# A selective-scan stage in one tower kernel: its inputs made chunk by chunk, the first rows spread by DMA, h kept in DRAM

**Profile.** How to read it: one execution, slowest core, us unless ns; L and a number is a source line. 1 busy time by engine, 2 the same in 40 slices (tenths; PEclk the granted TensorE clock), 3 DMA queues, 4 the chain that set the end, 5 groups by cost and what they waited for, 6 DMA issues and landing times. The chain is left out here.

```text
span 1604.7 us, 30629 instructions
## 1 busy us (share of the span) xinstructions
PE 1158.2 (72%) x6884; PEld 714.0 (44%) x6884; DVE 1316.6 (82%) x6998; ACT 707.1 (44%) x1883; POOL 883.6 (55%) x1501
## 2 busy tenths in 40 slices
PE   4689885777877777789777777777777775455542
PEld 2134331222332333235676767676776674223221
DVE  4645475898998989965788888888888885999996
ACT  3522386556446465414433333333333333454431
POOL 1000110898998998954465656566565652354344
PEclk9889996799899898899555555555555556676565
DMA  3035320000000000026100000000000000000000
GB/s 94 7 113 179 90 71 10 1 0 1 0 1 0 1 0 1 0 74 108 14 3 3 7 0 7 0 7 2 4 7 0 7 0 7 2 4 6 6 6 8
DMA packets 80295, 34.09 MB, mean 21 GB/s; under 512 B 57668, under 2 KB 73526, under 8 KB 80022
## 3 DMA queue, kind: packets, MB, share of 16 engines
q1 hardware_dynamic: 80230, 33.42, 8.7%
HBM read 28.82 MB, written 4.33 MB: 21 GB/s over the span
## 5 line engine op out<-in xcount | busy, mean ns | idle before, releaser
L2575 DVE TENSOR_TENSOR_SCAN ls_st<-ls_a,ls_carry,ls_b_ps 128x512 f32<-128x512 f32 x192 | 234.2, 1260 | 27.5 <-ACT ls_a L2488 27.5
L2388 POOL TENSOR_TENSOR ls_qs<-ls_st,ls_qq 128x1024 f32<-128x1024 f32 x96 | 225.5, 2358 | 34.5 <-DVE ls_st L2575 19.9
L1955 ACT ACTIVATE tc_wb<-tc_state_ps 128x34 f32<-128x34 f32 x257 | 51.2, 199 | 324.1 <-PE tc_state_ps L1943 323.4
L2427 PE MATMUL ls_y_ps<-ls_qs,top_ident 128*128 128x512 f32 x384 | 185.6, 630 | 6.6 <-POOL ls_qs L2388 6.6
L2375 POOL TENSOR_TENSOR ls_a<-ls_sig,ls_nk 128x1024 f32<-128x1024 f32 x72 | 169.4, 2353 | 9.9 <-ACT ls_nk L2473 9.9
L2488 ACT ACTIVATE ls_a<-ls_a 128x1024 f32<-128x1024 f32 x96 | 100.9, 1056 | 160.6 <-POOL ls_a L2375 123.4
L1943 PE MATMUL tc_state_ps<-l1t_grad,l1t_up 128*64 128x17 f32 x1024 | 164.2, 268 | 0.0
L1943 PEld LDWEIGHTS tc_state_ps<-l1t_grad,l1t_up 128*64 128x64 f32 x1024 | 153.7, 227 | 0.0
L1931 PE MATMUL tc_p_ps<-tc_wb,l1t_ab 128*64 128x17 f32 x512 | 93.5, 264 | 75.9 <-DVE tc_wb L2031 72.7
L1791 POOL COPY l1t_raw<-l1t_kT 128x32 f32 (+1 forms) x65 | 13.6, 209 | 216.6 <-PE tc_state_ps L1943 216.6
L2427 PEld LDWEIGHTS ls_y_ps<-ls_qs,top_ident 128*128 128x128 f32 x384 | 80.0, 210 | 113.8 <-issue 94.7
(11 more groups left out here) (440 smaller groups left out, 3507.5 us busy)
## 6 DMA issues: line engine op xcount, KB each, us to landing
moe_share<-comb_scratch SPq DMA_DIRECT2D x64, 128.0 KB, 2.9
l_moe_w<-in_moe_w SPq DMA_DIRECT2D x34, 192.0 KB, 2.5
turned_scratch<-l1t_token SPq DMA_DIRECT2D x8, 256.0 KB, 3.0
l1t_rows<-turned_scratch SPq DMA_DIRECT2D x8, 256.0 KB, 5.5
emb_ids_i<-in_ids SPq DMA_DIRECT2D x1, 1024.0 KB, 5.0
l1t_raw<-in_cos SPq DMA_DIRECT2D x4, 256.0 KB, 3.5
l1t_tokens<-in_sin SPq DMA_DIRECT2D x4, 256.0 KB, 4.0
hidden_scratch<-l1t_zbar SPq DMA_DIRECT2D x8, 128.0 KB, 3.2
```

What stands on the lines that cost most here:

```text
L2388: nc.gpsimd.tensor_tensor(qs[n % QS][:], st[n % ST][:], qq[:, 2 * p:2 * p + 2, :], ALU.mult).then_inc(S["qs_ready"], 1)
L2427: mm = nc.tensor.matmul(y_ps[:], ident[:], qs[n % QS][:, j, :], start=False, stop=(p == PAIRS_N - 1 and j == 1))
L2575: V.tensor_tensor_scan(st[n % ST][:, j, :], a_[p][:, j, :], b_ps[:, j, :], carry[:, k % NT, 2 * p + j:2 * p + j + 1], ALU.mult, ALU.add).t ...
```

**Starting point.**

| what | value |
|---|---|
| time, median of 3 runs | 1611.61 us (1609.34 to 1612.19) |
| the profiled execution | 1606.52 us, span 1604.7 us |
| VectorE busy | 1316.6 us (82% of the span) |
| TensorE busy | 1158.2 us (72%) |
| GpSimd busy | 883.6 us (55%) |
| ScalarE busy | 707.1 us (44%) |
| the 192 scan instructions, L2575 | 234.2 us, 1260 ns each |

**Task.**

```python
xz = xn @ in_proj_w.T                      # 2048 tokens, 2 x 768 channels
xl, z = jnp.split(xz, 2, -1)
xc = silu(conv_b + sum(xp[:, w:w + Lx, :] * conv_w[:, w] for w in range(3)))
dt_in, k, q = jnp.split(xc @ x_proj_w.T, [8, 16], -1)
dtv = dt_in @ dt_head_w.T

def step(S, inp):                          # once per token
    x_t, dt_t, k_t, q_t = inp
    d = jax.nn.sigmoid(dt_t + dt_b)
    k2 = k_t * k_t
    d = d / (1.0 + d * jnp.sum(k2, -1, keepdims=True))
    S = S * (1.0 - d[:, :, None] * k2[:, None, :]) + (d * x_t)[:, :, None] * k_t[:, None, :]
    y_t = jnp.einsum('bdn,bn->bd', S, q_t) + Dp * x_t
    return (S, y_t)
```

**Patch.**

`longhorn_inputs` works in 24 items, chunk outermost and channel tile innermost, each of 512 tokens; half of the first taps go from ScalarE to GpSimd. The key normalisation ("tail") of chunks 0 and 1 is done in the loop; those of chunks 2 and 3 move into the scan stage, beside steps 4 to 18 and 28 to 42. The normalisation's arrays are 128 wide where they were 512. The first chunk's 24 rows are written to DRAM and read back 24 times by DMA with a partition broadcast, in place of 24 matmuls and 24 ScalarE copies. The diagonal matrices of D move from VectorE to GpSimd and into the earlier block. h is written to DRAM at the end of layer 0 and read back after the scan.

```diff
+            @block.sync
+            def _(sp):
+                for c in range(NCH):
+                    sp.wait_ge(S["h_stored"], c + 1)
+                    sp.dma_start(h_scratch[:, cols(c)], h[:, cols(c)]).then_inc(h_written, 16)
+                sp.wait_ge(h_written, 16 * NCH)
...
+def longhorn_tiles(s):
+
+    return dict(sq=s.sb("sq", [XD, CH]), den=s.sb("den", [D, D]), inv=s.sb("inv", [D, D]), kept=s.sb("kept", [XD, CH]),
+                part=s.sb("part", [XD, CH], BF16), rest=s.sb("rest", [XD, CH]),
+                sum_k=s.sb("sum_k", [XD, D // NCH]), masks=s.sb("masks", [XD, 2]), spread=s.sb("spread", [D, NCH, XD]))
+
+
+KEYS = slice(32, 32 + K3)
+GROUPS_IN = 96
...
+    ITEMS = NCH * NT
+    RING = 4
+    BANKS = 3
+    TAILS = 2
...
+                for n, src in enumerate(("lh_pick_nk2", "lh_pick_k", "lh_pick_q")):
+                    if n:
+                        sp.wait_ge(S["picks_ready"], n)
+                    sp.dma_start(pick_f, dram[src]).then_inc(S["picks_loaded"], 16)
+                sp.wait_ge(S["picks_ready"], 3)
+                sp.wait_ge(S["k_ready"], 1)
+                sp.wait_ge(S["nk2_ready"], 1)
+                for x in range(3):
+                    sp.dma_start(row_scratch[x], xd[32 * (x + 1):32 * (x + 1) + NS, 0:CH]).then_inc(rows_written, 16)
+                sp.wait_ge(rows_written, 48)
+                for p in range(NS // 2):
+                    for dst, x in zip(rows, (2, 0, 1)):
+                        for j in range(2):
+                            sp.dma_start(dst[:, 2 * p + j, :],
+                                         row_scratch[x, 2 * p + j, :].partition_broadcast(D)).then_inc(rows_loaded[p], 16)
...
+                pool.wait_ge(ls_loaded, 16 * 5)
+                for i in range(NT):
+                    P.tensor_tensor(d_diag[:, i, :], ident[:], d_par[:, i:i + 1].broadcast_to([D, D]), ALU.mult)
...
+                for u in range(ITEMS + 4):
+                    if u < ITEMS:
+                        take_in(u)
+                    if u >= 4:
+                        project(u - 4)
+                    for c in range(TAILS):
+                        if u == NT * c + 11:
+                            sum_keys(c)
+                        if u == NT * c + 14:
+                            spread_inverse(c)
...
+                for u in range(ITEMS + 5):
+                    if u < ITEMS:
+                        copy(u)
+                    if u >= 3 and u - 3 < ITEMS:
+                        silu(u - 3)
+                    if u < ITEMS and by_act(u):
+                        first_tap(u)
+                    if u == NT + 16:
+                        act.wait_ge(S["k_ready"], 2)
+                        act.wait_ge(S["nk2_ready"], 2)
+                        nc.scalar.activation(part[:], xd[:, cols(1)], ACT.Copy).then_inc(S["part1_ready"], 1)
+                    if u == NT + 18:
+                        act.wait_ge(S["rest_ready"], 1)
+                        nc.scalar.activation(part[:], rest[:], ACT.Copy).then_inc(S["part2_ready"], 1)
+                    if u == ITEMS + 3:
+                        act.wait_ge(S["spread_ready"], TAILS)
+                        act.wait_ge(S["xd_stored"], TAILS)
+                        nc.scalar.activation(xd[0:NS, 0:TAILS * CH], flat(sp_ps[0:NS]), ACT.Ln).then_inc(S["log_done"], 1)
+                    if u >= 10 and (u - 10) % NT == 0:
+                        keep((u - 10) // NT)
...
+                def invert(c):
+                    dve.wait_ge(S["ks_ready"], c + 1)
+                    if c:
+                        dve.wait_ge(S["spread_ready"], c)
+                        dve.wait_ge(S["inv_ready"], c)
+                    V.tensor_scalar(den[:], ks_ps[:, 0:D], 1.0, None, ALU.add).then_inc(S["den_ready"], 1)
+                    dve.wait_ge(S["den_ready"], c + 1)
+                    V.reciprocal(inv[:], den[:]).then_inc(S["inv_ready"], 1)
+
+                def scale_keys(c):
                     dve.wait_ge(S["spread_ready"], c + 1)
+                    dve.wait_ge(S["xd_stored"], c + 1)
+                    V.tensor_tensor(xd[KEYS, cols(c)], xd[KEYS, cols(c)], sp_ps[KEYS, c, :], ALU.mult).then_inc(S["k_ready"], 1)
+                    V.scalar_tensor_tensor(out=xd[96:96 + K3, cols(c)], in0=sq[KEYS, :], scalar=-1.0, in1=sp_ps[KEYS, c, :],
+                                           op0=ALU.mult, op1=ALU.mult).then_inc(S["nk2_ready"], 1)
+
+                for u in range(ITEMS + 2):
+                    if u < ITEMS:
+                        second_tap(u)
+                    if 1 <= u <= ITEMS:
+                        third_tap(u - 1)
+                    for c in range(TAILS):
+                        if u == NT * c + 12:
+                            invert(c)
+                        if u == NT * c + 15:
+                            scale_keys(c)
+                    if u == NT + 17:
+                        dve.wait_ge(S["x_loaded"], 64)
+                        dve.wait_ge(S["part1_ready"], 1)
+                        V.scalar_tensor_tensor(out=rest[:], in0=part[:], scalar=masks[:, 0:1], in1=xd[:, cols(1)],
+                                               op0=ALU.mult, op1=ALU.add).then_inc(S["rest_ready"], 1)
+                    if u == NT + 19:
+                        dve.wait_ge(S["part2_ready"], 1)
+                        V.scalar_tensor_tensor(out=xd_parts[:, cols(1)], in0=part[:], scalar=masks[:, 1:2], in1=rest[:],
+                                               op0=ALU.mult, op1=ALU.add).then_inc(S["parts_ready"], 1)
...
-                dve.wait_ge(S["ks_ready"], NCH)
-                nc.vector.tensor_scalar(den[:], xl_ps[:, 0, :], 1.0, None, ALU.add).then_inc(S["den_ready"], 1)
-                dve.wait_ge(S["den_ready"], 1)
-                nc.vector.reciprocal(inv[:], den[:]).then_inc(S["inv_ready"], 1)
...
+        TAIL = {2: 4, 3: 28}
...
                 project_dt(0)
-                for p in range(PAIRS_N):
-                    for m in range(ITEMS):
-                        feed_row(0, p, m)
-                pe.wait_ge(S["diag"], NT)
...
+
+                nc.scalar.activation(warm[:], dt_b[:, 0:1], ACT.Sigmoid)
                 gate(0)
-                for m in range(ITEMS):
-                    take_row(0, 0, m)
                 add_one(0)
-                for p in range(1, PAIRS_N):
-                    for m in range(ITEMS):
-                        take_row(0, p, m)
+
...
+                def square_tail(c):
+                    if c > 2:
+                        act.wait_ge(S["nk2_ready"], c - 2)
+                    nc.scalar.activation(sq[0:GROUPS_IN, :], xd[0:GROUPS_IN, cols(c)], ACT.Square).then_inc(S["sq_done"], 1)
...
+                def invert(c):
+                    dve.wait_ge(S["taken"], ks_at[c])
+                    V.reciprocal(inv[:], den[:]).then_inc(S["inv_ready"], 1)
+
+                def scale_keys(c):
+                    dve.wait_ge(S["taken"], sp_at[c])
+                    V.tensor_tensor(xd[KEYS, cols(c)], xd[KEYS, cols(c)], kept[KEYS, :], ALU.mult).then_inc(S["k_ready"], 1)
+                    V.scalar_tensor_tensor(out=xd[96:96 + K3, cols(c)], in0=sq[KEYS, :], scalar=-1.0, in1=kept[KEYS, :],
+                                           op0=ALU.mult, op1=ALU.mult).then_inc(S["nk2_ready"], 1)
+
+                def split(c):
+                    dve.wait_ge(S["part1_ready"], c - 1)
+                    V.scalar_tensor_tensor(out=rest[:], in0=part[:], scalar=masks[:, 0:1], in1=xd[:, cols(c)],
+                                           op0=ALU.mult, op1=ALU.add).then_inc(S["rest_ready"], 1)
+
+                def split_again(c):
+                    dve.wait_ge(S["part2_ready"], c - 1)
+                    V.scalar_tensor_tensor(out=xd_parts[:, cols(c)], in0=part[:], scalar=masks[:, 1:2], in1=rest[:],
+                                           op0=ALU.mult, op1=ALU.add).then_inc(S["parts_ready"], 1)
+
+                make_a(0)
                 make_dx(0)
-                make_a(0)
...
+                    for c, at in TAIL.items():
+                        if n == at + 4:
+                            invert(c)
+                        if n == at + 8:
+                            scale_keys(c)
+                        if n == at + 11:
+                            split(c)
+                        if n == at + 14:
+                            split_again(c)
...
+                    sp.dma_start(h[:], h_scratch).then_inc(qnet_loaded, 16)
```

More of the change, by code:

```diff
@@ L2099, in longhorn_inputs @@
     with Scope(nc, "li") as s:
-        w_in = [s.sb(f"w_in{b}", [D, D]) for b in range(2)]
+        w_in = s.sb("w_in", [D, NT, D])
         w_x = s.sb("w_x", [D, NT, XD])
         conv_w, conv_b = s.sb("conv_w", [D, NT, 3]), s.sb("conv_b", [D, NT])
[L2103 to L2122, removed]
@@ L2123, in longhorn_inputs @@
-        w_loaded = (S["w_a"], S["w_b"])
+        xl = [s.sb(f"xl{b}", [D, NT, 2 + CH]) for b in range(2)]
+        acc = [s.sb(f"acc{b}", [D, CH]) for b in range(RING)]
```

(155 more changed lines are left out.)

235 lines of the change are left out of this document (108 added, 127 removed).

**Estimate beforehand.** It took a serial prologue before 289 us, then VectorE without idle time, as the bound. Scans 28 us earlier, less 7.5 us for two tails and 1 us for h's store, gave -19.5 us: 1592 us, range 1582 to 1604.

**Outcome.** The edit hardly moved the run time (+0.39%).

Over 16 runs each the changed kernel takes 1615.7 us (1612.35 to 1622.23) and the kernel before 1610.45 us (1605.05 to 1613.27): ratio 1.0039, 95% interval 1.0027 to 1.0051. The profiled execution of the changed kernel took 1622.23 us (span 1620.5 us), the longest of its sixteen runs, and that of the kernel before 1606.52 us, in the lower half of its own.

What follows compares the result with a forecast made beforehand.

Steps and rivals of the forecast that it cites:

- the forecast's 19.5 us of gain: Whole kernel: -28 us for earlier scans, +7.5 for tails, +1 for h's last store, sum -19.5 us, about 1592 us.
- The bound: From the second pair of scans on, VectorE's rows follow without idle time, and whatever is added to it is paid.
- The price of the two tails: Scan stage: each tail four passes over 512 columns and a small reciprocal, about 3.8 us; together 7 to 8 us on VectorE.
- The prologue's gain of 28 us: Before the scans: the second pair was to start near 260 us, about 28 us earlier than 288.8.
- the items: Input loop: with small waits 1.9 to 2.0 us per item, plus filling, the last item near 245 us.
- The forecast's 44 us of TensorE work: Input loop: 24 items with two matmul groups of 0.91 us each, 44 us of TensorE.
- the block ended at 264 us instead of 249: Input block: its end was expected near 249 us, with the last item near 245 us.
- The rows of chunk 0: Input block: chunk 0's rows were expected ready near 226 us, to be read back from then.
- The row broadcasts through DRAM: Reading back 6.3 MB in 31 us, first pair by about 237 us, last by 262 us, ahead of its step.
- The wait on h's last store: Wait for the last store of h to DRAM: about 1 us given back.
- The read-back of h: Reading h back from DRAM: expected to be hidden.
- The rival named for a slower end: Items lock step at 2.8 us or more, row DMAs at half rate stall first steps: about 1618 us; slower 0.06.

**Why the prediction was wrong: it priced work, and the cost was coupling.**

**The main cause.** The change was forecast to save 19 us, at 1592 us; it costs 5 (1615.7 against 1610.45 us). What sets the measured outcome is the normalisation tails of chunks 2 and 3 placed beside the scan steps: they lengthen the scan stage by 22.1 us (11.2 and 10.9), while the shorter prologue (all that comes before the second pair of scans) brings only 14.0 us in the profiled execution, some 16 on average, where 28 were forecast. With these two tails left out the stage ran at exactly the old pace (101.49 and 105.63 us between the scans that open chunks, as before) and the kernel took 1588.1 us. With the tails' price 14.6 us over the forecast's 7.5 and the prologue's gain some 12 us under it, the forecast's 19.5 us of gain are used up and more.

**The bound was right.** VectorE had no slack in the steady scan, and what was added to it was paid: no part of the tails' time was absorbed, and the stage's end came 8.1 us later in the profiled execution.

**The price of the two tails, 7 to 8 us for both and measured 22.1, was the step that failed.** The forecast counted only VectorE's own instructions. Their work was sized well: with two conflicts taken away the tails cost 4.0 and 4.3 us. The other 14 us are waits and stretched instructions; for chunk 2's tail, 7.2 us over its 4.0, they are 2.4 us of idle time before two scans, 2.1 us on a key product, 0.9 us on the tail's last instruction and 1.8 us more idle time at the chunk's end.

- ScalarE works in order. At the step where it takes the tail's matmul result out of PSUM, TensorE still stands behind the read-out (the sum over states) of earlier steps (the inverse was ready at 307.75 us, its matmul ran at 320.79 us), so ScalarE waited 8.39 us, and the add-one, its instruction that VectorE's next scan needs, waited with it. Taking the results one step later removed 4.3 us of the stage and 2.6 to 3.7 us of the time (1612.0 us).
- VectorE's key product with both inputs in SBUF took 2.74 us while GpSimd was multiplying, and the GpSimd products beside it 2.86 and 2.79 us instead of 2.35; the same product with one input in PSUM took 0.68 us. The Trainium skill, "SBUF — State Buffer", section "SBUF: two separate sides", states the rule: an instruction of VectorE with two SBUF inputs and one of GpSimd that reads SBUF hold a shared port pair exclusively, each for the whole instruction. This case's traces agree: 2.73 us against 0.68 us for the same shape. The tail's last instruction also has both inputs in SBUF: 1.73 and 1.53 us in the changed kernel, 0.87 us where no GpSimd instruction held it up.
- The two hide each other. The PSUM operand alone brought no time that can be told from noise (1614.65 us), because VectorE then waited longer for ScalarE; the later take alone brought 2.6 to 3.7 us, but let both products run into GpSimd (1.97 and 2.74 us). Both together brought 7.7 to 8.5 us of time (1607.2 us) and 13.8 us in the scan stage. The extra idle at the chunk ends (1.8 and 2.1 us) fell to 0.1 and 0.4 us with them; what makes it was not looked for.

**The prologue's gain of 28 us was the second step that failed, by some 12 us.** The second pair of scans starts 14.0 to 18.4 us earlier in the five profiles that have this prologue. From ScalarE's first copy of the input block to the second pair it takes 71.9 to 73.5 us instead of 92.2 (196.62 to 288.79 us), 18.7 to 20.3 us less; the rest of the lead is lost before it, because the block's first copy came up to 5.2 us later. Three terms were too small. First, the items: 1.9 to 2.0 us each were expected, and from the first item's copy to the last's they took 2.3 us on average (201.7 to 254.9 us over 23 intervals); an undisturbed one takes 1.7 us. The forecast's 44 us of TensorE work became 53.4 us, with a granted clock of 0.68 from 200 to 210 us against 1.00 before; what that costs on the path was not tried. The long items, 3.5 to 4.1 us, are those where ScalarE and TensorE wait in order for the tail of chunk 0 or 1. With those two tails left out the stretch from the first copy to the second pair was 4.7 us shorter (68.2 us), and the kernel took 1607.2 us, 7.1 to 8.5 less. Second, five of the six weight tiles report to one semaphore and the second item waits for all: in the changed kernel TensorE began the second item 3.4 us after the first (199.60 to 203.02 us). Third, the block ended at 264 us instead of 249 (its start was 4.2 us late), and not with its last item: logarithm, table load (1.28 us) and the last projections stand behind it. Only the waits for the tails were tested. The rows of chunk 0, expected near 226 us, were written to DRAM only from 239.5 us on, yet their reads landed before they were needed.

**What held.** The row broadcasts through DRAM ran at up to 392 GB/s, faster than the 205 GB/s of the forecast, and no scan waited for them. The wait on h's last store, priced at 1 us, cost 0.9 us at most: from the start of ScalarE's top_xn, which closes the layer-0 block, to the input block's first matmul the seven changed profiles take 5.3 to 6.4 us and the kernel before 5.5 us. The read-back of h, issued at 729.6 us and landed after 11.8 us, was first read at 1350 us. The last part of the layer-0 block came between 0.8 us earlier and 4.4 us later than before in the seven profiles that keep h in DRAM; in these TensorE's granted clock from 184 to 198 us was 0.76 to 0.95 of full speed (2.4 GHz), so for a part of it at the lower of the two levels (1.2 GHz), against 1.00 before. Whether the store of h plays a part in that was not tried.

**The rival named for a slower end** had slow items and row DMAs at half the rate, and a time of 1618 us. The items were slow, but at 2.3 us and not 2.8, and the DMAs were not; an outcome near its own (1615.7 us) came by luck, by a way that it did not name.

**What stays open.** In the parts after the scan stage, which the change does not touch but for h, the eight profiled executions took 898.9 to 906.5 us with nearly the same instructions (898.9 in the one of the kernel before). So the 16 us between the two profiled executions are not the change's 5. With the scan stage's end from each trace and the mean of these rests (903.0 us), five of the eight medians come out within 2 us; the changed kernel's is 3.3 us and the one without scan tails 4.0 us below that sum, the one with both edits 3.8 us above it. A single profile does not place a kernel better than that, and the cause of the spread was not looked for.

**What to carry to other kernels.**

Work moved beside a saturated stage costs its own time plus what its hand-overs do to engines that work in order: at each take of a result, ask which earlier work its producer still stands behind and what the taker owes to others next, and put the take where the result is long ready. Give VectorE one PSUM operand for each small product that is put between GpSimd's large ones. Undo suspected conflicts together as well as one by one: here two edits brought 0.7 and 4.3 us of the stage each alone and 13.8 us together.

**What the runs showed of the hardware that was not expected.**

- Beside a running GpSimd product, a product of VectorE over 24 x 512 elements took 0.68 us with one operand in PSUM and 2.74 us with both in SBUF. With both in SBUF, the first of two such products ran in 0.68 us while GpSimd's, started 0.05 us later, took 2.86 us instead of 2.35; the one behind it took 2.74 us: who came second paid.
- The broadcast of one 2 KB row to 128 partitions, 24 times over, ran at 392 GB/s at a DMA share of 1.05 from 250 to 260 us, above the 205 GB/s from issue to landing of the one large broadcast of the kernel before (1024 KB in 5.0 us).
- TensorE's granted clock just before the input block varied from one profiled execution to the next, 0.76 to 0.95 in the seven that keep h in DRAM, whose instructions there are the same, and 1.00 in the kernel before. The block's first matmul started 0 to 4.4 us later than in the kernel before (195.37 us there, 199.60 us in the changed one; 1.3 us of that were there already at the layer-0 matmul that starts at 185.30 us before and 186.60 us after).
